# Adjacency rows read straight from the input by two DMA queues instead of from an eightfold copy by one

### Which function is being tuned?

```python
diff = e[:, :, :, None] - offsets                # 64 offsets
g = jnp.exp(coeff * diff * diff)                 # 64 Gaussians of each adj value
h = ssp(jnp.einsum('bijg,fg->bijf', g, W1) + b1) # softplus - ln 2
Wf = jnp.einsum('bijf,gf->bijg', h, W2) + b2
Wf = Wf * A[:, :, :, None]
y = jnp.einsum('bjf,bijf->bif', rf, Wf * A[:, :, :, None])
```

### What does the change do?

The tensor `e_rows`, its copies and the wait for them are gone. A step's adj rows come from the input in two DMAs of 256 KB: the lower 64 partitions by SyncE's queue, the upper 64 by ScalarE's. ScalarE issues its half after the step's two Softpluses; its Gaussians wait for both halves.

```diff
-            def _(sp):                                    # SyncE, during layer 0
-                for b in range(B):
-                    rows = adjt[b].rearrange("(s r) i -> s (r i)", r=ROWS)
-                    sp.dma_start(e_rows[b].rearrange("s (h k) c -> (s h) k c", h=2),
-                                 rows.unsqueeze(1).to_broadcast([2 * PPG, SPREAD, ROWS * P])).then_inc(staged, 16)
...
-                sp.wait_ge(staged, 16 * B)
...
+            def load_adj(eng, r, side):
+                if r >= AG:
+                    eng.wait_ge(v_mm, 2 * (r - AG) + 2)
+                j = r % PPG * PAIR_ROWS + side * ROWS
+                half_p = slice(side * NG, (side + 1) * NG)
+                eng.dma_start(gauss[r % AG][half_p, :].rearrange("p (j i) -> p j i", i=P),
+                              adjt[r // PPG, j:j + ROWS].partition_broadcast(NG)).then_inc(g_in[r % AG], 16)
...
-                def load_adj(r):
-                    if r >= AG:
-                        sp.wait_ge(v_mm, 2 * (r - AG) + 2)
-                    src = e_rows[r // PPG, r % PPG].unsqueeze(1).to_broadcast([2 * SPREAD, NG // SPREAD, ROWS * P])
-                    sp.dma_start(gauss[r % AG], src).then_inc(g_in[r % AG], 16)
...
-                            load_adj(b * PPG + s + LEAD)
+                            load_adj(sp, b * PPG + s + LEAD, 0)
                         load_a2(b, s, taken)
...
-                        act.wait_ge(g_in[k % AG], 16 * (k // AG + 1))
+                        act.wait_ge(g_in[k % AG], 32 * (k // AG + 1))
...
                             nc.scalar.activation(ha[:, (2 * r + u) % WS, :], ps_v[:, u, :], ACT.Softplus,
                                                  bias=col[:, C_B1:C_B1 + 1]).then_inc(sp_ok, 1)
+                    if b * PPG + s + LEAD < B * PPG:
+                        load_adj(act, b * PPG + s + LEAD, 1)
                     if s % 2 == 0 and b < B:
                         gaussians(b * PPG + s)
```

More of the change, by code:

```diff
@@ L27 @@
 PPG = P // PAIR_ROWS
-SPREAD = 8
 HPAIRS = PPG // 2
@@ L47, in build @@
     coeff = float(np.float32(-0.5) / (width * width))
-    e_rows = nc.dram_tensor("e_rows_dram", (B, PPG, 2 * SPREAD, ROWS * P), F32).ap()
     a2_rows = nc.dram_tensor("a2_rows_dram", (B, P, P), F32).ap()
@@ L67, in build @@
         row = sb("row", [P, 6, P])
-        staged = sem("adj_staged")
         pick = sb("pick", [P, P], BF16)
@@ L230, in build @@
                 for n in ("ah_ok", "xs_ok", "s_ok", "st_ok", "o_ok", "t_ok", "r_ok"))
-            @block.sync
-            def _(sp):
-                for b in range(B):
-                    rows = adjt[b].rearrange("(s r) i -> s (r i)", r=ROWS)
-                    sp.dma_start(e_rows[b].rearrange("s (h k) c -> (s h) k c", h=2),
-                                 rows.unsqueeze(1).to_broadcast([2 * PPG, SPREAD, ROWS * P])).then_inc(staged, 16)
             @block.gpsimd
@@ L880, in _ @@
                 for r in range(LEAD):
-                    load_adj(r)
+                    load_adj(sp, r, 0)
                 for b in range(B):
@@ L964, in step @@
                                                  bias=col[:, C_B1:C_B1 + 1]).then_inc(sp_ok, 1)
+                    if b * PPG + s + LEAD < B * PPG:
+                        load_adj(act, b * PPG + s + LEAD, 1)
                     if s % 2 == 0 and b < B:
                         gaussians(b * PPG + s)
+                for r in range(LEAD):
+                    load_adj(act, r, 1)
                 all_pairs(act, step)
```

### Where does the old version spend its time?

One profiled execution on the slowest core, in us unless ns is written; L12 is line 12 of the kernel. 1 busy time (PEld: TensorE's weight loads), 2 busy tenths in 40 slices (PEclk: granted clock), 3 DMA queues, 4 the chain that ended last, 5 costly groups with the idle time before them and its releaser, 6 DMA issues. The chain is left out here.

```text
span 4036.5 us, 68279 instructions
## 1 busy us (share of the span) xinstructions
PE 3710.8 (92%) x26528; PEld 2819.3 (70%) x26528; DVE 2865.0 (71%) x3740; ACT 3122.7 (77%) x3801; POOL 155.7 (4%) x261
## 2 busy tenths in 40 slices
PE   6688886699999999999999999999999999999996
PEld 6577765566677777777777767777767776777774
DVE  4235569676777777777777777777777777777778
ACT  3245554688889888899899888989889888888883
POOL 2110006300000000000000000000000000000000
PEclk9899989899999999999999999999999999999998
DMA  9400001899998989988888998889999999999892
GB/s 296 137 1 1 1 1 43 204 248 245 252 255 265 252 254 256 262 265 263 264 267 261 248 243 256 262 265 255 243 252 264 241 255 242 260 254 254 262 247 68
DMA packets 208862, 874.26 MB, mean 217 GB/s; under 512 B 45344, under 2 KB 61856, under 8 KB 142880
## 3 DMA queue, kind: packets, MB, share of 16 engines
q1 hardware_dynamic: 207952, 868.30, 79.0%
q10 hardware_dynamic: 592, 1.58, 0.1%
HBM read 855.12 MB, written 48.23 MB: 224 GB/s over the span
## 5 line engine op out<-in xcount | busy, mean ns | idle before, releaser
L924 PEld LDWEIGHTS l_ps_y<-big 128*128 128x128 f32 x16384 | 1871.0, 192 | 182.4 <-issue 182.4
L924 PE MATMUL l_ps_y<-big 128*128 128x128 f32 x16384 | 1968.7, 278 | 0.6 <-DVE big L995 0.6
L995 DVE SCALAR_TENSOR_TENSOR big<-big,adj_t 128x1024 f32<-128x1024 f32 x1024 | 1249.2, 1220 | 599.1 <-DMA adj_t<-a_rows_dram 382.4
L963 ACT ACTIVATE big<-l_ps_v,col 128x1024 f32<-128x1024 f32 x1024 | 1086.8, 1113 | 403.4 <-PE l_ps_v L899 400.4
L984 DVE TENSOR_TENSOR big<-l_ps_rf,wt 128x1024 f32<-128x1024 f32 x1024 | 1249.2, 1220 | 194.5 <-PE l_ps_rf L912 192.1
L899 PE MATMUL l_ps_v<-big,w 64*128 64x512 f32 x2344 | 552.9, 591 | 16.6 <-ACT big L954 16.4
L912 PE MATMUL l_ps_rf<-big,pick 64*128 64x512 bf16 x2048 | 395.9, 383 | 90.0 <-DMA big<-adj_parts_dram 43.2
L899 PE MATMUL l_ps_v<-l_gauss_more,w 64*128 64x512 f32 x1752 | 411.7, 589 | 0.0
L912 PEld LDWEIGHTS l_ps_rf<-big,pick 64*128 64x128 bf16 x2048 | 100.4, 93 | 445.2 <-DVE big L984 250.1
L899 PEld LDWEIGHTS l_ps_v<-big,w 64*128 64x128 f32 x2344 | 226.0, 189 | 165.3 <-issue 140.5
L950 ACT ACTIVATE big<-big,col 128x1024 f32<-128x1024 f32 x293 | 324.3, 1147 | 12.1 <-DMA big<-e_rows_dram 12.1
(11 more groups left out here) (119 smaller groups left out, 2324.3 us busy)
## 6 DMA issues: line engine op xcount, KB each, us to landing
adj_t<-a_rows_dram SPq DMA_DIRECT2D x512, 1024.0 KB, 19.3
big<-e_rows_dram SPq DMA_DIRECT2D x293, 512.0 KB, 21.1
l_gauss_more<-e_rows_dram SPq DMA_DIRECT2D x219, 512.0 KB, 20.8
e_rows_dram<-in_adjt_dram SPq DMA_DIRECT2D x64, 512.0 KB, 18.4
adj_parts_dram<-l3p_cut SPq DMA_DIRECT2D x96, 64.0 KB, 1.8
big<-adj_parts_dram SPq DMA_DIRECT2D x256, 24.0 KB
a_rows_dram<-big SPq DMA_DIRECT2D x32, 128.0 KB, 2.0
out_dram<-x_all SPq DMA_DIRECT2D x16, 256.0 KB, 2.4
```

Source lines behind the costliest of these rows:

```text
L924: last = nc.tensor.matmul(ps_y[:, 0:P], ws[:, w, c], ha[:, w, c], start=s == 0 and u == 0 and j == 0, stop=s == PPG - 1 and u == 1 and j = ...
L963: nc.scalar.activation(ha[:, (2 * r + u) % WS, :], ps_v[:, u, :], ACT.Softplus, bias=col[:, C_B1:C_B1 + 1]).then_inc(sp_ok, 1)
L995: nc.vector.scalar_tensor_tensor(dst, dst, -LN2, sides, ALU.add, ALU.mult).then_inc(ha_ok, 1)
```

### How fast was the old version?

| | |
|---|---|
| measured time, median of 3 | 4,051.92 us |
| profiled execution: its own time / span | 4,038.24 / 4,036.5 us |
| busy: PE / ACT / DVE | 92% / 77% / 71% |
| granted TensorE clock, mean | 0.981 |
| DMA busy in most slices of the loop | 0.8 to 0.9, at 241 to 267 GB/s |
| adj row loads, 512 x 512 KB, issue to landing | 20.8 to 21.1 us |
| squared row loads, 512 x 1,024 KB, issue to landing | 19.3 us |
| copies into `e_rows`, 64 x 512 KB | 18.4 us |

### What happened to the run time?

Change in run time: +0.53%.

The kernel after took 4,064.78 us against 4,048.31 us, medians of 20 runs each; the ratio over all runs is 1.0053, 95% interval 1.0031 to 1.0076, that of the two medians 1.0041. It is slower by some half a per cent. The profiled execution spans 4,046.4 us against 4,036.5 us.

A forecast was written before the change was run, and what follows sets the result against it. The prediction took late DMA transfers, holding up DVE and then PE, to cost layer 3's pair loop 100 us. 4,052 - 50 (loop) - 5 (staging) + 10 (issues) gave 4,007 us, 8 times in 10 between 3,930 and 4,120.

The forecast's parts named there:

- Some 100 us of the loop are lost to late transfers and can be won: Layer 3's pair loop: about 0.19 us a step is lost as DVE waits for late squared rows, 100 us in all.
- Half of these are won: Pair loop: half the adj bytes leave the squared rows' queue and unrepeated rows may cost less, counted as -50 us.
- one place can be read many times without harm: DMA source: at the end, squared rows read by all partitions from one place kept engines only 52% busy at 206 GB/s.
- Staging, -5 us: Beside the first layers: the staging copy goes, but had ended long before its rows are read, so about -5 us.
- ScalarE's issues, +10 us: Pair loop: one DMA issue a step just fits ScalarE's slack, but late Softpluses cost some 0.02 us a step, +10 us.
- The way to the other side: Pair loop: 64 partitions reading one 4 KB row delay transfers; 0.2 us a step more, 4,150 us; slower by over 0.5%: 0.32.

### Why was the prediction wrong?

The main cause: each new load fills 64 neighbouring partitions, and such loads slow the DMA engines. With the same two loads, queues and source rows, but one load put on the even and the other on the odd partitions, the kernel took 3,883.2 us instead of 4,064.8, and the loop 3,081 us instead of 3,245. (That kernel mixes up the rows of the two halves, with the same operations and sizes.) The kernel before had a handicap of its own, the form of its load's source: 16 copies in DRAM, each read into 8 partitions. Reading 128 different rows of the input instead, it took 3,926.5 us (loop 3,082 us) with the rows in a plain list and 4,051.3 us with the rows as 16 groups of 8. The change took that handicap of 117 us away and put one of 164 us in its place, so 47 us of loop were lost where 117 us could have been won, and 37 us won elsewhere did not make up for it.

The Trainium skill, "SBUF — State Buffer", section "Door 1: The DMA port swizzle (why `[64,N]` ≈ `[32,N]`)", says that DMA bandwidth depends on how many of 16 ports into SBUF a load's partitions reach, and by its table partitions 0 to 63 reach eight of them, as do 64 to 127, while the even partitions reach all sixteen. The two placements of the halves agree with it: a 4 KB piece (one block of adj rows into one partition) took 274 ns on average into 64 neighbouring partitions and 189 ns into 64 even or odd ones. The kernel before does not follow from it: its 128 partitions reach all sixteen ports by the same table, and its pieces took 271 ns, against 166 ns with 128 rows in a plain list. Whether the two slow forms have one cause, such as which engine writes which partitions, no run here shows.

Point by point:

- **Some 100 us of the loop are lost to late transfers and can be won: right.** Four changed kernels, three whose load fills all 128 partitions from one row or a plain list of rows and the one with even and odd partitions, reached a loop of 3,081 to 3,082 us, against 3,198 us before and the 3,082 us that the prediction had worked out from PE's undisturbed step of 6.02 us. So 117 us were to be won.
- **Half of these are won, because half of the adj bytes leave the queue of the squared rows (1 MB a step) and rows that are not repeated in DRAM may cost less: this is the step that failed.** It expected -50 us and the loop took 47 us more. That one place can be read many times without harm was right: 128 partitions reading one 4 KB row took 161 ns a piece, and reading 128 different rows 166 ns. But the repetition had not been the cost, so taking it away as such won nothing. The bytes left the queue, but each step's transfers grew from 5.83 to 6.20 us of the DMA engines' time, over the 6.02 us that PE needs for a step, and the choice of queue no longer mattered: with both halves back in SyncE's queue the kernel took 4,063.1 us, the same. The growth sits in the squared rows: their 8 KB pieces went from 446 to 487 ns (128 pieces on 16 engines, so 8 x 41 = 328 ns a step) though nothing about them was changed, while the adj pieces went from 271 to 274 ns.
- **Staging, -5 us: mis-sized, -37 us.** The prediction looked at when the copy has to have landed. What counted was that SyncE was busy issuing it until 127.0 us, while the compute engines had ended layer 0 by 89.7 us and stood still for the 37.3 us between.
- **ScalarE's issues, +10 us: mis-sized, 0.** An issue took 0.47 us of ScalarE's instruction stream beside a running Softplus. With the issues in place and the halves on the even and the odd partitions, PE was busy 1,000.00 of 1,000 us.
- **The way to the other side, that 64 partitions reading one 4 KB row hold the transfers up: near the cause.** It named the 64 partitions and blamed the reading. Two loads of 64 neighbouring partitions that both read the same row took 4,077.9 us, no better, and one load of 128 partitions that read one row 3,883.9 us, so it is the filling. Its price, 0.2 us a step more than before, was twice the 0.09 us measured (47.2 / 512).

The sum of 4,007 us was -45 us; the profiled executions have -37 + 47 = +10 us, the medians +16.5 us. The direction was wrong. That the time still lies within the stated range is in part luck: the loop came out 97 us worse than forecast, and staging and issues, both mis-sized, gave 42 us back.

### What carries over to other kernels?

Before planning a saving in transfers, work out what one piece costs in the busy stretch (here 271 ns for 4 KB) and compare it with the same piece in a kernel where it runs undisturbed (161 ns): here a gap that large went away with the form of the load, its bytes and its queue unchanged, so the form is to be tried first. In these runs it was best to let a load fill all 128 partitions from a source written as a plain list, or, where it can only fill 64, choose ones that spread over all of them, such as every second one. And ask of every early copy not only when it has landed but until when its issuing engine is held: here the next phase began only when SyncE, the last engine, was through.

### What did the runs show of the hardware that was not expected?

- A load of 64 partitions slowed another load: the squared rows' 8 KB pieces took 487 ns beside halves of neighbouring partitions and 342 ns beside halves of even and odd ones.
- The way in which a source is written changes the time of as many bytes into the same partitions: with 128 different rows as a plain list a 4 KB piece took 166 ns, with 16 groups of 8 rows 271 ns; the kernels took 3,926.5 and 4,051.3 us.
- A second queue won 3% without making the pieces much faster: with the repeated rows of the kernel before issued by ScalarE, 4 KB pieces took 264 ns against 271, but the squared rows landed after 11.8 us instead of 18.8 and the kernel took 3,944.6 us. How the engines share their time between the two queues, no run here shows.
- 64 copies of 512 KB kept SyncE's instruction stream busy for 87.2 us, 1.36 us each, where a load in the loop took it 0.33 to 0.52 us; the DMA engines were fully busy meanwhile (1.01 of the stretch from 89.7 to 127.0 us), so it may be their pace, but that was not tried.
